# Expert second products bunched per expert, router biases taken off the matmul pairs

**Profiler page.** One profiled execution on the slowest core, in us unless ns is written; L12 is line 12 of the kernel. 1 busy time (PEld: TensorE's weight loads), 2 busy tenths in 40 slices (PEclk: granted clock), 3 DMA queues, 4 the chain that ended last, 5 costly groups with the idle time before them and its releaser, 6 DMA issues.

```text
span 126.7 us, 2587 instructions; the slowest of 8 cores (125.6 to 126.7 us)
## 1 busy us (share of the span) xinstructions
PE 119.0 (94%) x892; PEld 111.3 (88%) x892; DVE 89.0 (70%) x294; ACT 75.6 (60%) x189; POOL 42.5 (34%) x68
## 2 busy tenths in 40 slices
PE   6899999999999999999998999999999997999980
PEld 6798899999999999978896878889798996999970
DVE  0068366343999989965777989999998987886022
ACT  4351956656567369668791867778592922873220
POOL 6043549953673400023754424050323051000011
PEclk9999999999999999999999999999999999999998
DMA  4999994734499997000000000000000000000001
GB/s 67 223 316 305 369 311 170 244 83 175 138 301 272 334 327 290 0 0 3 5 3 0 0 0 3 0 5 0 3 0 0 5 0 0 0 0 5 0 0 41
DMA packets 2463, 12.66 MB, mean 100 GB/s; under 512 B 273, under 2 KB 657, under 8 KB 2194
## 3 DMA queue, kind: packets, MB, share of 16 engines
q1 hardware_dynamic: 2450, 12.49, 31.8%
HBM read 12.36 MB, written 0.13 MB: 99 GB/s over the span
## 4 chain that ended last, share of the span: by engine, by line
PE 85%; DVE 4%; DMA 3%; issue 2%; ACT 2%; POOL 1%; POOLq 0%
PE bank L469 11%; PE bank L368 11%; PE bank L373 10%; PE bank L369 10%; PE bank L378 5%; PE bank L597 4%; PE bank L628 3%; DMA first<-in_first 3%; PE bank L604 3%; PE bank L572 3%; PE bank L362 2%; PE bank L653 2%; PE bank L681 2%; PE bank L687 1%; PE bank L654 1%
## 5 line engine op out<-in xcount | busy, mean ns | idle before, releaser
L356 POOL TENSOR_TENSOR rs<-mv,minus_half 128x1 f32<-128x1 f32 (+1 forms) x18 | 10.7, 603 | 55.3 <-DVE mv L332 55.3
L810 ACT ACTIVATE g<-bank,router 128x256 f32<-128x256 f32 x32 | 15.1, 473 | 13.9 <-PE bank L373 13.9
L1103 DVE SCALAR_TENSOR_TENSOR p<-bank,router,g 128x256 f32<-128x256 f32 x32 | 15.3, 478 | 11.0 <-ACT g L810 9.4
L1325 POOL TENSOR_TENSOR w1lo<-expert,w1hi 128x512 fp32r<-128x512 f32 x14 | 17.7, 1286 | 10.5 <-ACT w1hi L756 10.4
L368 PE MATMUL bank<-x1hi,w1hi 128*128 128x256 f32 x64 | 20.8, 324 | 0.4 <-ACT x1hi L762 0.4
L469 PE MATMUL bank<-expert,p 128*128 128x128 f32 x128 | 19.5, 277 | 0.0
L373 PE MATMUL bank<-x1lo,w1hi 128*128 128x256 f32 x64 | 18.3, 285 | 0.0
L369 PE MATMUL bank<-x1hi,w1lo 128*128 128x256 f32 x64 | 18.2, 284 | 0.0
L469 PEld LDWEIGHTS bank<-expert,p 128*128 128x128 f32 x128 | 17.0, 191 | 0.2
L378 PE MATMUL bank<-mean_of 128*128 128x128 f32 x98 | 15.6, 305 | 1.0 <-POOL rst L1305 1.0
L378 PEld LDWEIGHTS bank<-mean_of 128*128 128x128 f32 x98 | 14.4, 223 | 1.0 <-POOL rst L1305 1.0
(11 more groups left out here) (209 smaller groups left out, 283.8 us busy)
## 6 DMA issues: line engine op xcount, KB each, us to landing
expert<-in_expert SPq DMA_DIRECT2D x7, 768.0 KB, 9.2
tern<-in_tern SPq DMA_DIRECT2D x1, 2816.0 KB, 20.2
att_w<-in_att_w SPq DMA_DIRECT2D x1, 1536.0 KB, 10.7
late<-in_late SPq DMA_DIRECT2D x1, 887.5 KB, 16.0
expert<-in_expert SPq DMA_DIRECT2D x1, 512.0 KB, 6.1
first<-in_first SPq DMA_DIRECT2D x1, 256.0 KB, 3.7
second<-in_second SPq DMA_DIRECT2D x1, 256.0 KB, 4.0
expert<-in_expert SPq DMA_DIRECT2D x1, 256.0 KB, 7.1
```

Of the source, the lines that this page charges most:

```text
L356: nc.gpsimd.tensor_tensor(rs[:, t:t + n], mv[:, t:t + n, 1], minus_half[:, 0:n], ALU.pow).then_inc(steps.sem, 1)
L810: nc.scalar.activation(g[:, s % 2, :], gate_bank[s % 2][:, 0:N], ACT.Gelu_apprx_tanh, bias=router[:, at:at + 1]).then_inc(moe_gelu, 1)
L1103: nc.vector.scalar_tensor_tensor(out=p[:, e % 2, j, :], in0=up_bank[s % 2][:, 0:N], scalar=router[:, at:at + 1], in1=g[:, s % 2, :], op0=A ...
L1325: nc.gpsimd.tensor_tensor(w1lo[:, e % W1SETS, half], expert[:, e % SLOTS, EXPERT["w1"]][:, half], w1hi[:, e % W1SETS, half].bitcast(F32), ...
```

**Starting point.**

| | before |
|---|---|
| time, median of 3 runs | 128.93 us (128.63 to 129.02) |
| profiled execution, its own time | 128.48 us |
| its span, slowest core | 126.7 us (cores 125.6 to 126.7) |
| granted TensorE clock, per core | 0.993 to 1.0 |
| PE busy | 119.0 us, 94% |
| DVE busy | 89.0 us, 70% |
| ACT busy | 75.6 us, 60% |
| POOL busy | 42.5 us, 34% |
| chain of waits | PE 85%, DVE 4%, DMA 3% |

**Reference program.**

```python
h = x @ Wr1 + br1                              # Wr1: 128 x 64
mu = mean(h); var = mean((h - mu) ** 2)
h = gelu((h - mu) * rsqrt(var + 1e-6) * ln_scale + ln_bias)
router_logits = h @ Wr2 + br2                  # Wr2: 64 x 8
...                                            # softmax, top 2, weights normalised: expert_mask
for e in range(8):
    x12 = x @ W1[e] + b1[e]                    # W1[e]: 128 x 1024
    x1, x2 = split(x12)
    y = (x1 * gelu(x2)) @ W2[e] + b2[e]        # W2[e]: 512 x 128
    output = output + y * expert_mask[:, :, e]
```

**Modification.** The second products of an expert are all issued behind the second step of the next expert, instead of one step's at a time; the last expert's stand behind the last step. The bias of the router's first layer is added by VectorE, which writes the sum to SBUF for what follows; that of its second layer becomes row 65 of the weights, against a row of ones in `hT`. The constant for the variance is now set once by GpSimd in the statistics, where VectorE had two small operations to place it. The router's turn moves from step 8 to 7 on TensorE, its gelu from step 9 to 8 on ScalarE. The buffers `mv` and `rmv` of means and variances have their two inner axes exchanged, everywhere that they are used.

```diff
@@ -37,6 +37,8 @@
 FREED = {5: 2, 6: 3, 7: 4}
 BIAS_AT = 4
 LAG = 2
+DOWNS = {e * FC + LAG - 1: range((e - 1) * FC, e * FC) for e in range(1, E)}
+DOWNS[STEPS - 1] = range(STEPS - FC, STEPS - LAG)
 
 C1_PE, C1_VEC, C1_POOL = (0, 3), 1, 2
 GELU_ORDER = (1, 0, 2, 3)
...
@@ -183,8 +185,8 @@
 
 
         hn = sb("hn", [P, T, R])
-        rstat = (sb("rst", [P, T, 9]), sb("rmv", [P, T, 2]), sb("rrs", [P, T]))
-        hT = sb("hT", [R, N])
+        rstat = (sb("rst", [P, T, 9]), sb("rmv", [P, 2, T]), sb("rrs", [P, T]))
+        hT = sb("hT", [R + 1, N])
         best = sb("best", [P, T, E])
         which = sb("which", [P, T, E], mybir.dt.uint32)
         whichf = sb("whichf", [P, T, 2])
...
@@ -270,10 +272,10 @@
         mix_vec = Steps(sem("mix_vec"), ("clipk", 1), ("clipq", 1), ("kv", T), ("q", T),
                         *norm_steps(before=("gated", "sum")), ("x1lo", T))
         mix_pool = Steps(sem("mix_pool"), ("rk", 1), ("rq", 1), ("rstd", 1))
-        w1_hi, w1_lo, first_lo = sem("w1_hi"), sem("w1_lo"), sem("first_lo")
+        w1_hi, w1_lo, first_lo, one_row = sem("w1_hi"), sem("w1_lo"), sem("first_lo"), sem("one_row")
         route_pe = Steps(sem("route_pe"), ("h", 1), ("hT", 1), ("logit", 1), ("wT", 1), ("b2", 1))
         route_act = Steps(sem("route_act"), ("gelu", 1), ("lead", 1), ("wT", 1))
-        route_vec = Steps(sem("route_vec"), ("stats", T), ("spread", 1), ("cleared", 1), ("aggr", T), ("norm", T), ("best", T), ("which", T),
+        route_vec = Steps(sem("route_vec"), ("hidden", 1), ("stats", T), ("aggr", T), ("norm", T), ("best", T), ("which", T),
                           ("less", 1), ("whichf", 1), ("first", T), ("apart", T), ("both", T), ("twice", T), ("weight", 1),
                           ("acc", 1))
         route_pool = Steps(sem("route_pool"), ("rstd", 1))
...
@@ -473,14 +475,10 @@
 
             def route_h():
                 pe.wait_ge(router_got, 16)
-                pe.wait_ge(set_pool.sem, set_pool.after("ones"))
                 pe.wait_ge(mix_act.sem, mix_act.after("x1F", T - 1))
                 for t in range(T):
-                    nc.tensor.matmul(route_bank[:, t * R:(t + 1) * R], ones[0:1, :], router[0:1, ROUTER["br1"]],
-                                     start=(t == 0), stop=False)
-                for t in range(T):
                     mm = nc.tensor.matmul(route_bank[:, t * R:(t + 1) * R], x1F[:, tile(t)], router[:, ROUTER["wr1"]],
-                                          start=False, stop=(t == T - 1))
+                                          start=(t == 0), stop=(t == T - 1))
                 mm.then_inc(route_pe.sem, 1)
 
             def route_turn():
...
@@ -491,12 +489,10 @@
 
             def route_logits():
                 pe.wait_ge(route_act.sem, route_act.after("gelu"))
-                for t in range(T):
-                    nc.tensor.matmul(route_bank[:, t * E:(t + 1) * E], ones[0:1, :], router[0:1, ROUTER["br2"]],
-                                     start=(t == 0), stop=False)
-                for t in range(T):
-                    mm = nc.tensor.matmul(route_bank[:, t * E:(t + 1) * E], hT[:, tile(t)], router[0:R, ROUTER["wr2"]],
-                                          start=False, stop=(t == T - 1))
+                pe.wait_ge(one_row, 1)
+                for t in range(T):
+                    mm = nc.tensor.matmul(route_bank[:, t * E:(t + 1) * E], hT[:, tile(t)], router[0:R + 1, ROUTER["wr2"]],
+                                          start=(t == 0), stop=(t == T - 1))
                 mm.then_inc(route_pe.sem, 1)
 
             def route_weights():
...
@@ -519,7 +515,7 @@
                 else:
                     pe.wait_ge(w1_lo, 2 * (e - 1) + part + 1)
 
-            aside = {1: route_h, 8: route_turn, 11: route_logits, 19: route_weights, 21: route_bias}
+            aside = {1: route_h, 7: route_turn, 11: route_logits, 19: route_weights, 21: route_bias}
             pe.wait_ge(mix_act.sem, mix_act.after("x1hi", T - 1))
             for s in range(STEPS):
                 e, j = divmod(s, FC)
...
@@ -540,8 +536,8 @@
                     w1_ready(e, 1)
                 hi_products(up, hi[:, up_w], lo[:, up_w], x1hi[:], True)
                 lo_product(up, hi[:, up_w], x1lo[:], True).then_inc(moe_up, 1)
-                if s >= LAG:
-                    down(s - LAG)
+                for n in DOWNS.get(s, ()):
+                    down(n)
                 if s in aside:
                     aside[s]()
             for s in range(STEPS - LAG, STEPS):
...
@@ -768,7 +764,7 @@
 
             def route_gelu():
                 act.wait_ge(route_pe.sem, route_pe.after("hT"))
-                nc.scalar.activation(hT[:], route_bank[0:R, N:2 * N], ACT.Gelu_apprx_tanh, scale=router[0:R, ROUTER["r_g"]],
+                nc.scalar.activation(hT[0:R, :], route_bank[0:R, N:2 * N], ACT.Gelu_apprx_tanh, scale=router[0:R, ROUTER["r_g"]],
                                      bias=router[0:R, ROUTER["r_b"]]).then_inc(route_act.sem, 1)
 
             def route_lead():
...
@@ -797,7 +793,7 @@
                 at = slice(ATT[f"{i}q"].start, ATT[f"{i}qsw"].stop)
                 nc.scalar.mul(q_w[:, i, :], att_w[:, at], col("gain", i)).then_inc(q_scaled, 1)
 
-            aside = {9: route_gelu, 15: route_lead, 20: route_wT, **{25 + i: lambda i=i: scaled_kv(i) for i in range(L)},
+            aside = {8: route_gelu, 15: route_lead, 20: route_wT, **{25 + i: lambda i=i: scaled_kv(i) for i in range(L)},
                      29: lambda: scaled_q(0)}
             for s in range(STEPS):
                 e, j = divmod(s, FC)
...
@@ -932,6 +928,7 @@
         @block.vector
         def _(dve):
 
+            nc.vector.memset(hT[R:R + 1, :], 1.0).then_inc(one_row, 1)
             m = mix_vec
             for n, name in enumerate(("k2", "q2")):
 
...
@@ -993,22 +989,20 @@
 
             def route_hidden():
                 dve.wait_ge(route_pe.sem, route_pe.after("h"))
-                for t in range(T):
-                    nc.vector.bn_stats(rst[:, t, 0:6], hidden[t]).then_inc(route_vec.sem, 1)
-                after("stats", T - 1)
-                dve.wait_ge(set_pool.sem, set_pool.after("eps4"))
-                nc.vector.scalar_tensor_tensor(out=rst[:, :, 8], in0=rst[:, :, 2], scalar=1e-6 * R, in1=rst[:, :, 5],
-                                               op0=ALU.add, op1=ALU.add).then_inc(route_vec.sem, 1)
-                after("spread")
-                nc.vector.tensor_scalar(rst[:, :, 2:6:3], rst[:, :, 2:6:3], 0.0, None, ALU.mult).then_inc(route_vec.sem, 1)
-                after("cleared")
-                for t in range(T):
-                    nc.vector.bn_aggr(rmv[:, t, :], rst[:, t, :]).then_inc(route_vec.sem, 1)
+                nc.vector.tensor_tensor(hn[:], route_bank[:, 0:T * R].rearrange("p (t r) -> p t r", t=T),
+                                        router[:, ROUTER["br1"]].unsqueeze(1).to_broadcast([P, T, R]), ALU.add).then_inc(route_vec.sem, 1)
+                after("hidden")
+                for t in range(T):
+                    nc.vector.bn_stats(rst[:, t, 0:6], hn[:, t, :]).then_inc(route_vec.sem, 1)
+                dve.wait_ge(set_pool.sem, set_pool.after("eps5"))
+                for t in range(T):
+                    after("stats", t)
+                    nc.vector.bn_aggr(rmv[:, :, t], rst[:, t, :]).then_inc(route_vec.sem, 1)
 
             def route_norm():
                 dve.wait_ge(route_pool.sem, route_pool.after("rstd"))
                 for t in range(T):
-                    nc.vector.tensor_scalar(hn[:, t, :], hidden[t], rmv[:, t, 0:1], rrs[:, t:t + 1],
+                    nc.vector.tensor_scalar(hn[:, t, :], hn[:, t, :], rmv[:, 0, t:t + 1], rrs[:, t:t + 1],
                                             ALU.subtract, ALU.mult).then_inc(route_vec.sem, 1)
 
             def route_best():
...
@@ -1302,10 +1296,9 @@
 
             nc.gpsimd.memset(mean_of[:], 1.0 / N).then_inc(set_pool.sem, 1)
             nc.gpsimd.memset(minus_half[:], -0.5).then_inc(set_pool.sem, 1)
-            nc.gpsimd.memset(rstat[0][:, :, 6:8], 0.0).then_inc(set_pool.sem, 1)
-            for eps in (1e-5, 1e-12):
-                nc.gpsimd.memset(st[eps][:, :, 6:8], 0.0).then_inc(set_pool.sem, 1)
-                nc.gpsimd.memset(st[eps][:, :, 8:9], eps * D).then_inc(set_pool.sem, 1)
+            for stats, m2 in ((st[1e-5], 1e-5 * D), (st[1e-12], 1e-12 * D), (rstat[0], 1e-6 * R)):
+                nc.gpsimd.memset(stats[:, :, 6:8], 0.0).then_inc(set_pool.sem, 1)
+                nc.gpsimd.memset(stats[:, :, 8:9], m2).then_inc(set_pool.sem, 1)
             nc.gpsimd.memset(ones[:], 1.0).then_inc(set_pool.sem, 1)
             nc.gpsimd.memset(c1F[:], 0.0).then_inc(set_pool.sem, 1)
             nc.gpsimd.memset(x2F[:], 0.0).then_inc(set_pool.sem, 1)
...
@@ -1422,7 +1415,7 @@
         "router": packed(ROUTER, {
             "wr1": v["L0_ffn_Wr1"], "br1": row(v["L0_ffn_br1"]), "r_g": below(v["L0_ffn_ln_scale"][:, None]),
```

(19 more changed lines are left out.)

**Effect.** The kernel now needs 1.2% more time.

| | before | after |
|---|---|---|
| time, median of 6 runs each, on one chip | 128.78 us (128.16 to 129.16) | 130.21 us (129.71 to 130.66) |
| ratio, 95% interval | | 1.012 (1.0094 to 1.0146) |
| span of the profiled execution, slowest core | 126.7 us (median of the cores 126.1) | 128.5 us (median 127.6) |
| expert stage, median of the 8 cores | 41.6 us | 43.2 us |
| what follows it, every core | 72.1 to 72.2 us | 72.2 to 72.3 us |

The kernel is 1.43 us slower, all of it in the expert stage: what follows lasts the same in both traces.

What follows compares the result with a forecast made beforehand. TensorE was taken to bound the expert stage; stalls of 2 to 3 us against 1.1 to 1.8 us of saved work left about +0.6 us, giving 129.5 us, between 127.8 and 130.5 us.

Steps and rivals of the forecast that it cites:

- Removing the bias products saves 1.0 us: Expert stage, TensorE: two small bias products removed in each of two places, forecast to save 0.5 us at each place.
- The new order saves up to 0.1 us an expert: Expert stage, TensorE: bunching second products avoids turns between the two kinds of product, up to 0.1 us saved an expert.
- The up product of step 5 waits 1.2 us for p of step 3, behind the router's statistics: Early expert stage: TensorE's step 5 needs the bank freed by VectorE's p of step 3, starting at 18.28 us; 1.2 us lost.
- 0.6 us in each of two or three bursts, and the last p 0.5 us later: Around step 18: VectorE needs 1.11 us a step, so TensorE waits 0.6 us per burst; last expert's p 0.5 us later.
- The other side: Expert stage: VectorE starts bursts caught up, only the first stall remains; 128.2 us, or 127.8 with all order saving; faster 0.30.

**Why the prediction was right in direction and less than half in size.**

It forecast 129.5 us, +0.6 us, slower at 0.52; measured is +1.43 us (ratio 1.012, 1.0094 to 1.0146), within its range, but more than twice the forecast difference. The sum behind it is not right either: its stalls, 1.2 us in the opening, two or three times 0.6 us and 0.5 us at the end, make 2.9 to 3.5 us and not the 2 to 3 us that it went on with. Added up rightly, against 1.1 to 1.8 us of saved work, they give 1.1 to 2.4 us, and the measured 1.43 us would lie inside. That would have been partly luck, as the opening's stall was put too small and the later ones too large.

**The main cause.** The order of the second products is the whole loss: alone, in the kernel before, it cost 2.4 us (131.00 against 128.62). Its larger part, 1.6 us in the full change and 1.9 us alone, is in the first six of the expert stage's 32 steps. ScalarE has the high part of expert 2's weights between the gelus of steps 0 and 1, and these weights land at 14.6 to 16.1 us. Step 3 of TensorE needs the bank that the gelu of step 1 frees. Before, the second products of expert 0 filled TensorE's time around that wait; bunched, all of them come behind it. From the end of the wait for the weights to the start of step 6 it was 4.8 us before, on the three cores where that wait set it, and 5.87 us after, on all eight. It was 4.8 us too with the router's part of the change and the old order, and 6.02 us with the new order alone. With that split moved behind the gelus of steps 2 and 3, and all else as changed, the kernel took 128.69 us, level with before. With expert 0's second products spread again instead (and the router's bias sum kept in PSUM) it was 4.8 us again, the opening 7.93 us against 8.98 and the kernel 128.85 us. The two parts' own runs do not add up, 2.4 - 0.3 = 2.1 us against 1.43: the bunch hides 0.7 us of a wait for VectorE that the router's part brings, told next.

**"Removing the bias products saves 1.0 us": the work went, half of the time did not.** Each place lost more work than the 0.5 us forecast: the first 0.7 us (the step with it took 1.85 us before and 1.13 where nothing waited), the second 0.7 to 0.8 us (1.08 to 0.37 us on TensorE; steps 10 to 13 took 5.09 against 5.92). But the first came to nothing in the time: it stands in the opening, whose end is set by the weights' landing. With the router's part alone the kernel took 128.31 us against 128.62, and its opening 7.70 us against 7.42; only the one core that did not wait for the weights was shorter, 6.88 us. There a second wait, which the prediction did not have, ate 0.7 us more: the normalisation, now reading SBUF, took 2.6 us instead of 0.59. With the sum back in PSUM that kernel took 127.94 us.

**"The new order saves up to 0.1 us an expert": hardly.** Four bunched steps, each taken where nothing waited (steps 14, 15, 16 and 13), took 0.80 + 0.72 + 0.71 + 2.41 = 4.64 us, against 4 x 1.165 = 4.66. Going from one kind of product to the other costs next to nothing here: it gives at most 0.2 us in all.

**"The up product of step 5 waits 1.2 us for p of step 3, behind the router's statistics": the failed step.** A stall in the opening was forecast, with the wrong cause and too small. It was taken as 1.2 us, or 0.7 us net of the router's saving. Measured is 1.6 us net, 2.3 us with the 0.7 us that the router's product really saved. VectorE's statistics account for little: with ScalarE's split moved out of the way, step 5 was 0.24 us longer than its work. The forecast kept the start of p of step 3 at the 18.28 us that it had before, 5.3 us after step 0; but that row moves with TensorE, and in that kernel it started 4.5 us after step 0 (16.77 against 12.25 us, core 7). The step left out ScalarE's order and the DMA: in the trace of before on core 6, the slowest, the split of expert 2 at 14.81 us shows no wait, but on four other cores it waited 0.40 to 1.05 us for the weights, and on three of these TensorE was already 0.2 to 0.4 us late at step 6, without a wait marked in its rows.

**"0.6 us in each of two or three bursts, and the last p 0.5 us later": right in kind, too large.** Steps 14 to 29 took 1.02 us more (0.13, 0.27, 0.21, 0.41 by expert), against 1.2 to 1.8 us forecast for the bursts, and nothing of the 0.5 us forecast behind them. Bunching experts 1 to 7, measured by two kernels that differ only in it from step 6 on, costs 1.2 us. Up to step 25 VectorE's p ends the waits. In the last burst it is mostly ScalarE, which has scalings of attention weights between its gelus, as its timeline after (core 7) shows:

```profile
48.42 0.48 ACT L806 ACTIVATE g<-bank,router 128x256 f32<-128x256 f32 x1 [1.49 <-PE bank L375]
48.79 0.90 ACT L789 ACTIVATE expert<-att_w,late 128x256 f32<-128x256 f32 x2
49.59 0.46 ACT L806 ACTIVATE g<-bank,router 128x256 f32<-128x256 f32 x1
49.95 0.90 ACT L789 ACTIVATE expert<-att_w,late 128x256 f32<-128x256 f32 x2
```

A gelu every 1.16 us (49.59 to 50.75) cannot follow steps of 0.71 us.

**The other side** (VectorE caught up at each burst, only the first stall left, 128.2 us) did not come: the first stall alone, 2.3 us, was larger than the whole saving, 1.5 us.

What stays open: how much of the 1.6 us in the opening comes from the second products having moved and how much from weights that happened to land later in the profiled execution after (2.8 to 4.0 us after the start of step 0 on all eight cores, against 2.4 to 3.1 us on the four cores that waited before). The step from 4.8 to 5.87 us shows 1.1 us of it. The timed runs agree with the whole, since with the split moved the kernel was level with before (128.69 us), but they do not part the two.

**What to carry to other kernels.**

Small pieces that alternate with large ones on a full engine are also what hides the waits of its neighbours; before they are bunched, every neighbour's queue has to be followed through the bare stretch, on every core, for a wait that is mostly absorbed today: a DMA wait of 0.4 to 1.1 us on ScalarE, which cost TensorE 0 to 0.4 us and did not show on the slowest core, was the sign here. Work for later that waits for data should not stand ahead of work that the busiest engine needs now. And an operation moved off that engine to another has to be costed with its new operands' place, not only its size.

**What the runs showed of the hardware that was not expected.**

Two VectorE operations of 128 x 64 fp32 took 334 ns each from PSUM and 1.3 us each from SBUF, while GpSimd ran subtractions of 1.25 us back to back; put back to PSUM they took 0.59 us for both again. In the full change they took 576 and 1318 ns: about what was left of GpSimd's current operation. The Trainium skill, page "SBUF — State Buffer", section "SBUF: two separate sides", says that VectorE in its two-port modes and GpSimd share a pair of SBUF ports as an exclusive lock, held for a whole instruction while the other blocks; its page "VectorE: DVE Perf Modes", section "Why PSUM operands drop a tier", says that an operand in PSUM rules such a mode out. The traces agree with both: 1.3 us beside 1.25 us of GpSimd from SBUF, 334 ns from PSUM beside the same work.

That it takes GpSimd, and not SBUF alone, is seen in the trace of the kernel before. VectorE's diagonal matrices are the same kind of operation, 128 x 128 from SBUF to SBUF (core 7):

```profile
35.25 1.15 DVE L1083 TENSOR_SCALAR diag<-second,late 128x128 f32<-128x128 f32 x1
37.84 0.28 DVE L1083 TENSOR_SCALAR diag<-second,late 128x128 f32<-128x128 f32 x1
...
40.05 1.23 DVE L1083 TENSOR_SCALAR diag<-second,late 128x128 f32<-128x128 f32 x1
...
35.03 2.52 POOL L1325 TENSOR_TENSOR w1lo<-expert,w1hi 128x512 fp32r<-128x512 f32 x2 [1.62 <-ACT w1hi L756]
39.91 2.53 POOL L1325 TENSOR_TENSOR w1lo<-expert,w1hi 128x512 fp32r<-128x512 f32 x2 [2.36 <-ACT w1hi L756]
```

With GpSimd idle one takes 0.28 us; begun while GpSimd subtracts, it takes 1.15 or 1.23 us and ends 0.1 us after the subtraction that was running (about 36.29 and 41.17 us, with the two of a row taken as equally long). So the price of such an operation from SBUF beside GpSimd could be read ahead of the change. That the port lock is the cause is the Trainium skill's account; what the traces show is that such a short operation of VectorE ends just behind GpSimd's.

The start of step 6 followed the row that had waited for expert 2's weights by the same time to within 0.02 us on all eight cores of the changed kernel (5.86 to 5.88), although the weights landed up to 1.5 us apart.
